# Attention scores from split queries and keys, exponentials two quarters wide, and copies shared out by step

### Which function is being tuned?

```python
h = relu(layernorm(x))
x = x + graph_attention(adj, h, W, attn)            # 2048 x 256, all rows on every core
h = relu(layernorm(x))
# the second layer, for the core's own 256 rows
hs, ht = layer_norm(h) * scale + bias, layer_norm(h_target) * scale + bias
q = (ht @ Wq + bq).reshape(T, 8, 32) / sqrt(32)
k = (hs @ Wk + bk).reshape(S, 8, 32)
v = (hs @ Wv + bv).reshape(S, 8, 32)
logits = einsum('thd,shd->hts', q, k)
logits = where(adj != 0, logits, -1e30)
probs = softmax(logits, axis=-1)
ctx = einsum('hts,shd->thd', probs, v).reshape(T, 256)
ht = layer_norm(ht + ctx @ Wo + bo) * scale + bias
out = x + ht + gelu(ht @ W1) @ W2                   # W1 256 x 1024, W2 1024 x 256
```

### What does the change do?

Queries and keys are split into fp32r parts by GpSimd (`split_queries`, `split_keys`), and from round 4 on a round's scores are three products per head, high by high, high by low, low by high, summed in PSUM; rounds 0 to 3 stay in float32. The order of the products is part by part, the four heads in a row. The ring holds pairs of chunks side by side, six chunks instead of five, so that ScalarE takes the exponentials of two rounds (1024 columns) in one instruction. The copies of transposes are dealt out by the step: ScalarE takes 2, 3, 4 and 1 of four, by the step's number modulo four, instead of two in every step, and the order of its work follows. Some buffers are laid out elsewhere.

```diff
--- before.py
+++ after.py
@@ -65,7 +65,7 @@
 ADJ_SLOTS = 3
 POST = 9
 
-PAST_EARLY = 810
+PAST_EARLY = 842
 CH = 4
 BLK = NT // CH
 UNITS = HEADS * TT
@@ -75,7 +75,8 @@
 QUADS = UNITS // QUAD
 ROUNDS = UNITS
 LEAD_ROUNDS = 5
-CHUNKS_KEPT = 5
+CHUNKS_KEPT = 6
+PAST_RING = 5120
 TURN_BANKS = 3
 LAST_SCORED = ROUNDS - LEAD_ROUNDS
 
@@ -128,7 +129,7 @@
         wo, shift_masked = sb("wo", [P, KC, D]), sb("shift_masked", [P, TT, D])
         last_rows = sb("last_rows", [P, 4, D])
         ln2s, ln2b, bor, bvr = (last_rows[:, i, :] for i in range(4))
-        sums, sum_all = sb("sums", [P, QUADS, QUAD, CH]), sb("sum_all", [P, TT, HEADS])
+        sums, sum_all = sb("sums", [P, QUADS, QUAD, 2]), sb("sum_all", [P, TT, HEADS])
         past_early = sb("past_early", [P, PAST_EARLY])
         whole_weights = ExitStack()
         key_value = sb("key_value", [P, 2, KC, D], scope=whole_weights)
@@ -158,9 +159,16 @@
         graph.close()
 
 
-        ring = sb("ring", [P, CHUNKS_KEPT, QUAD, BANK])
+        scores_kept = ExitStack()
+        ring = sb("ring", [P, CHUNKS_KEPT // 2, QUAD, WIDE], scope=scores_kept)
+        scores_kept.close()
+        hidden = sb("hidden", [P, TT, HID])
+        hidden_a, hidden_b = (sb(n, [P, MC, ROWS], F32R) for n in ("hidden_a", "hidden_b"))
+        post_a, post_b = (sb(n, [P, KC, ROWS], F32R) for n in ("post_a", "post_b"))
+        past_ring = sb("past_ring", [P, PAST_RING])
+        key_a, key_b = (sb(n, [P, KC, N], F32R) for n in ("key_a", "key_b"))
         probs = sb("probs", [P, 2, QUAD, BANK])
-        hidden = sb("hidden", [P, TT, HID])
+        query_a, query_b = (sb(n, [P, KC, ROWS], F32R) for n in ("query_a", "query_b"))
         post, summed, contextTT, final = (sb(n, [P, TT, D]) for n in ("post", "summed", "contextTT", "final"))
 
         whole = ExitStack()
@@ -168,8 +176,6 @@
         whole.close()
         w1_b, w2_b = sb("w1_b", [P, KC, HID], F32R), sb("w2_b", [P, MC, D], F32R)
         w1_a, w2_a = sb("w1_a", [P, KC, HID], F32R), sb("w2_a", [P, MC, D], F32R)
-        hidden_a, hidden_b = (sb(n, [P, MC, ROWS], F32R) for n in ("hidden_a", "hidden_b"))
-        post_a, post_b = (sb(n, [P, KC, ROWS], F32R) for n in ("post_a", "post_b"))
 
 
         pq = ps("pq", [P, 2, WIDE])
@@ -199,6 +205,8 @@
 
         W_spread, W_lifted, W_high, W_low, weight_parts_made = sems("W_spread W_lifted W_high W_low weight_parts_made")
 
+        K_query_high, K_query_low, K_high, K_low = sems("K_query_high K_query_low K_high K_low")
+
         C_qk, C_least, C_probs, C_T, C_copied_act, C_copied_dve, C_av, C_contextT, C_turned, C_recip, C_ctx = sems(
             "C_qk C_least C_probs C_T C_copied_act C_copied_dve C_av C_contextT C_turned C_recip C_ctx")
 
@@ -247,11 +255,23 @@
 
         def copied_by_act(n):
 
-            return (0, 2) if n < LAST_SCORED else (0,)
+            if n == 0:
+                return (2, 3)
+            if n < LAST_SCORED:
+                return ((1, 3), (0, 2, 3), (0, 1, 2, 3), (0,))[n % CH]
+            return ((), (3,), (3,), (0, 2), (0, 2))[n - LAST_SCORED]
 
         def copied_by_dve(n):
 
-            return (1, 3) if n < LAST_SCORED else (1, 2, 3)
+            return tuple(i for i in range(QUAD) if i not in copied_by_act(n))
+
+        def chunk(n, i):
+
+            return ring[:, n // 2 % (CHUNKS_KEPT // 2), i, n % 2 * BANK:(n % 2 + 1) * BANK]
+
+        def split_pieces(m, r):
+
+            return (1 - m) * CH + r + 1
 
         def act_copies(n, i):
 
@@ -411,7 +431,29 @@
                 pool.tensor_tensor(part_b, whole, part_a.bitcast(F32), ALU.subtract).then_inc(weight_parts_made, 1)
 
 
+            def split_queries():
+
+                pool.wait_ge(Q_whole, KC)
+                pool.wait_ge(B_T, PARTS * NT)
+                pool.wait_ge(B_av, PARTS * NT)
+                pool.tensor_scalar(flat(query_a[:]), flat(queryT[:]), 1.0, None, ALU.mult).then_inc(K_query_high, 1)
+                pool.wait_ge(K_query_high, 1)
+                pool.tensor_tensor(flat(query_b[:]), flat(queryT[:]), flat(query_a[:]).bitcast(F32), ALU.subtract).then_inc(K_query_low, 1)
+
+            def split_keys(m, r):
+
+                at = slice(r * BANK, (r + 1) * BANK)
+                pool.wait_ge(E_key, KC * ((r + 1) * BLK // 2 - 1) + m + 1)
+                pool.tensor_scalar(key_a[:, m, at], keyT[:, m, at], 1.0, None, ALU.mult).then_inc(K_high, 1)
+                pool.wait_ge(K_high, split_pieces(m, r))
+                pool.tensor_tensor(key_b[:, m, at], keyT[:, m, at], key_a[:, m, at].bitcast(F32), ALU.subtract).then_inc(K_low, 1)
+
+            split_queries()
+            for r in range(CH):
+                split_keys(1, r)
             stage_d_adds()
+            for r in range(CH):
+                split_keys(0, r)
             for piece in range(8):
                 weight_parts(piece)
 
@@ -579,7 +621,7 @@
 
             def turn_probs(n, i):
                 if step(n):
-                    pe.wait_ge(C_probs, place(n, i))
+                    pe.wait_ge(C_probs, place(n // 2, i))
                     wait_turn_bank(pe, n, i)
                     if n > CH and n % CH == 2 and i == 0:
                         pe.wait_ge(C_ctx, 2 * (n // CH) - 1)
@@ -588,7 +630,7 @@
                         if i == TURN_BANKS - 1:
                             pe.wait_ge(E_value, PAIRS)
                     for k in range(BLK):
-                        last = turn(turn_bank(n, i)[:, k * P:(k + 1) * P], ring[:, n % CHUNKS_KEPT, i, k * P:(k + 1) * P])
+                        last = turn(turn_bank(n, i)[:, k * P:(k + 1) * P], chunk(n, i)[:, k * P:(k + 1) * P])
                     last.then_inc(C_T, 1)
 
             def turn_context(q):
@@ -617,7 +659,21 @@
                         pe.matmul(score_bank(i), queryT[here, m, t * P:(t + 1) * P], keyT[here, m, r * BANK:(r + 1) * BANK], start=True, stop=True).then_inc(C_qk, 1)
 
             def score_round(n):
-                score_heads(n, range(QUAD))
+
+                if LEAD_ROUNDS - 1 <= n < ROUNDS:
+                    q, r = divmod(n, CH)
+                    t, m = divmod(q, KC)
+                    pe.wait_ge(K_query_low, 1)
+                    pe.wait_ge(K_low, split_pieces(m, r))
+                    pe.wait_ge(C_least, n * QUAD)
+                    products = [(query_a, key_a), (query_a, key_b), (query_b, key_a)]
+                    for j, (query, key) in enumerate(products):
+                        for i in range(QUAD):
+                            here = slice(i * HD, (i + 1) * HD)
+                            last = pe.matmul(score_bank(i), query[here, m, t * P:(t + 1) * P], key[here, m, r * BANK:(r + 1) * BANK],
+                                             start=(j == 0), stop=(j == len(products) - 1))
+                            if j == len(products) - 1:
+                                last.then_inc(C_qk, 1)
 
             def weigh_values(n):
 
@@ -675,11 +731,11 @@
                 else:
                     project_values((s - 4) // 2)
 
-            score_round(0)
+            score_heads(0, range(QUAD))
             weigh(NT - 1, 1)
             turn_rows(NT - 2)
             project_values(LAST - 1)
-            score_round(1)
+            score_heads(1, range(QUAD))
             pe.wait_ge(E_bent, NT - 1)
             pe.wait_ge(E_straight, NT - 1)
             keep_warm(pa[:, 0, 0:D], 4)
@@ -752,10 +808,9 @@
                 return last
 
             turn_probs(0, 0)
-            turn_probs(0, 1)
             score_round(LEAD_ROUNDS - 1)
-            turn_probs(0, 2)
-            turn_probs(0, 3)
+            for i in range(1, QUAD):
+                turn_probs(0, i)
             score_round(LEAD_ROUNDS)
 
             for n in C_STEPS:
@@ -990,15 +1045,14 @@
             copy_keys(LAST)
 
 
-            def exponentiate(n, i):
-                if step(n):
-                    q, c = divmod(n, CH)
-                    slot = q % 2 * QUAD + i
-                    if c == 0:
-                        act.wait_ge(C_least, place(n + CH - 1, i))
-                    here = ring[:, n % CHUNKS_KEPT, i, :]
-                    act.activation(here, here, ACT.Exp, bias=least[:, slot, CH - 1:CH], scale=-1.0,
-                                   accum_out=sums[:, q, i, c:c + 1]).then_inc(C_probs, 1)
+            def exponentiate(pair, i):
+                if pair < ROUNDS // 2:
+                    q, half = divmod(pair, 2)
+                    if half == 0:
+                        act.wait_ge(C_least, place(q * CH + CH - 1, i))
+                    here = ring[:, pair % (CHUNKS_KEPT // 2), i, :]
+                    act.activation(here, here, ACT.Exp, bias=least[:, q % 2 * QUAD + i, CH - 1:CH], scale=-1.0,
+                                   accum_out=sums[:, q, i, half:half + 1]).then_inc(C_probs, 1)
 
             def copy_turned(n, i):
                 if step(n) and i in copied_by_act(n):
@@ -1032,27 +1086,38 @@
             exponentiate(0, 0)
             exponentiate(0, 1)
             copy_values(LAST)
```

(51 more changed lines are left out.)

### What did one profiled run look like?

How to read it: one execution, slowest core, us unless ns; L and a number is a source line. 1 busy time by engine, 2 the same in 40 slices (tenths; PEclk the granted TensorE clock), 3 DMA queues, 4 the chain that set the end, 5 groups by cost and what they waited for, 6 DMA issues and landing times.

```text
span 288.0 us, 6463 instructions; the slowest of 8 cores (285.1 to 288.0 us)
## 1 busy us (share of the span) xinstructions
PE 272.8 (95%) x2418; PEld 237.3 (82%) x2418; DVE 242.8 (84%) x538; ACT 217.2 (75%) x390; POOL 72.0 (25%) x109
## 2 busy tenths in 40 slices
PE   7899988999999999999999999999699899999886
PEld 6588868889999999999999999866466665778675
DVE  3788999999999989899898966788899999969332
ACT  3355599897988898888988996235989899897441
POOL 3123000431233203321133113142079930002020
PEclk9799999999999999999999999999999999999999
DMA  7997384662422443234323000000710000000001
GB/s 141 265 341 276 132 258 142 185 248 80 159 99 76 164 166 117 85 129 167 146 65 119 0 2 2 0 1 2 256 39 2 1 2 2 0 3 3 2 0 39
DMA packets 7649, 28.22 MB, mean 98 GB/s; under 512 B 1089, under 2 KB 3649, under 8 KB 5058
## 3 DMA queue, kind: packets, MB, share of 16 engines
q1 hardware_dynamic: 7618, 27.80, 29.0%
HBM read 27.54 MB, written 0.26 MB: 97 GB/s over the span
## 4 chain that ended last, share of the span: by engine, by line
PE 71%; DVE 14%; ACT 6%; issue 5%; POOL 2%; DVEq 0%; POOLq 0%
PE pa L526 27%; PE pq L430 8%; PE pq L617 7%; PE pt L430 6%; PE pa L634 4%; PE pt L558 4%; PE pt L572 4%; PE pa L578 3%; ACT ring L1000 3%; DVE ring L1234 2%; PE pa L750 2%; PE pq L459 2%; PE pa L430 2%; DVE edge_mask L1116 2%; DVE edge L1138 2%
## 5 line engine op out<-in xcount | busy, mean ns | idle before, releaser
L526 PE MATMUL pa<-proj_a,weight_a 128*128 128x256 f32 x256 | 74.9, 293 | 1.0 <-DVE weight_b L1145 0.7
L526 PE MATMUL pa<-proj_a,weight_b 128*128 128x256 f32 x256 | 72.4, 283 | 0.0
L526 PE MATMUL pa<-proj_b,weight_a 128*128 128x256 f32 x256 | 72.4, 283 | 0.0
L526 PEld LDWEIGHTS pa<-proj_a,weight_a 128*128 128x128 f32 x256 | 48.7, 190 | 3.3 <-issue 3.2
L526 PEld LDWEIGHTS pa<-proj_b,weight_a 128*128 128x128 f32 x256 | 48.8, 191 | 0.0
L526 PEld LDWEIGHTS pa<-proj_a,weight_b 128*128 128x128 f32 x256 | 48.7, 190 | 0.0
L1000 ACT ACTIVATE ring<-ring,least 128x512 f32<-128x512 f32 x64 | 45.7, 719 | 1.4 <-DVE least L1234 1.4
L1145 DVE TENSOR_TENSOR weight_b<-pq,weight_a 128x1024 fp32r<-128x1024 f32 x32 | 39.1, 1223 | 6.0 <-ACT weight_a L858 5.7
L385 POOL TENSOR_TENSOR brstd<-own_var,minus_half 128x1 f32<-128x1 f32 x16 | 8.8, 549 | 126.0 <-DVE own_var L1176 126.0
L430 PE MATMUL pq<-ident,edge 128*128 128x128 f32 x256 | 33.4, 273 | 2.5 <-ACT edge L879 1.4
L1234 DVE CUSTOM_DVE_ANT_0 ring<-pq,mask,least 128x512 f32<-128x512 f32 x48 | 33.2, 746 | 2.1 <-PE pq L617 1.7
(11 more groups left out here) (183 smaller groups left out, 533.5 us busy)
## 6 DMA issues: line engine op xcount, KB each, us to landing
adj_in<-in_adj SPq DMA_DIRECT2D x18, 1024.0 KB, 6.0
x_tile<-in_x SPq DMA_DIRECT2D x16, 128.0 KB, 3.2
w<-in_W SPq DMA_DIRECT2D x2, 1024.0 KB, 8.1
x_in_rows<-in_x SPq DMA_DIRECT2D x3, 512.0 KB, 8.4
x_in_rows<-in_x SPq DMA_DIRECT2D x2, 256.0 KB, 3.0
key_value<-in_Wkv SPq DMA_DIRECT2D x1, 512.0 KB, 9.7
last_rows<-in_late_rows SPq DMA_DIRECT2D x1, 512.0 KB, 6.5
w<-in_W SPq DMA_DIRECT2D x1, 256.0 KB, 5.3
```

Source lines behind the costliest of these rows:

```text
L526: last = pe.matmul(pa[:, t % 2, 0:D], weights[:, h, k * P:(k + 1) * P], rows[:, j, :], start=(j == 0 and i == 0), stop=(j == NT - 1 and i ...
```

### How long did it take before?

| | before |
|---|---|
| median of the runs | 289.8 us |
| the profiled execution's own time | 289.77 us |
| span of its slowest core | 288.0 us (all cores 285.1 to 288.0) |
| TensorE, VectorE, ScalarE, GpSimd busy | 95%, 84%, 75%, 25% of the span |
| rounds of attention, first scores to last value product | 183.4 to 268.0 us |
| busy in 209 to 223 us (14 us): TensorE, VectorE, ScalarE, GpSimd | 14.00, 13.62, 12.48, 12.23 us |
| busy in 251 to 262 us (11 us): the same | 10.73, 8.16, 10.72, 0.21 us |
| ScalarE copy of a transpose, 128x512, mean | 0.58 us |
| GpSimd, high and low part of a 128x512 block of weights | 1.50 and 1.28 us |
| granted clock of TensorE, that core | 0.993 of full speed |

### Did it help?

Slower: a run takes 1.6% more time than it did.

The kernel after takes 294.6 us (median of 4 runs, 294.08 to 294.76) against 289.8 us before (median of 3, 289.53 to 290.04; a fourth run of 310.49 us fell in the chip's slower state and is not counted). The ratio is 1.0163, with an interval of 1.0143 to 1.0183. Forecast were 285.5 us and a range of 281.5 to 289.5: the kernel became slower where a small gain was forecast. The profiled execution took 294.57 us.

A forecast was written before the change was run, and what follows sets the result against it. VectorE was taken to set the distance of scoring rounds, with TensorE waiting. Gains of 2.1 us from copies, 0.5 at the start and 1.7 after the last masks sum to 4.3 us less: 285.5 us, range 281.5 to 289.5.

The forecast's parts named there:

- What bounds the stage: Scoring rounds 5 to 14: VectorE's masks and copies, about 4.0 us plus context work, set the 4.30 us distance; TensorE waits.
- The scores: Scoring rounds: about 0.77 us against 1.07 to 1.14 us; the 0.3 us lies beside VectorE, so little gain.
- Overlap of the row quarters: Split scores: three one-pass waves of 512 columns on four overlapping quarters, about 0.77 us.
- The way to slower that was named: Quarters don't overlap: twelve products take 3.1 us, 2 us more in eleven rounds, about 308 us; no chance of its own.
- Wide exponentials: ScalarE: one of 1024 columns takes about 1.15 us where two took 1.4; some 2 us saved per quad, spent on copies.
- Copies: VectorE in rounds 1 to 10: 13 copies instead of 20, 4.5 us less, of which 2.1 us counted as gain.
- Start and tail: 0.5 us gained at the start; 1.7 us after the last masks, where ScalarE alone ends the chain.
- GpSimd: GpSimd's splits, some 2.8 us per block, end ahead of each round that needs them.

### Why was the prediction wrong?

The main cause of the measured outcome is the new order of ScalarE's and VectorE's work on the exponentials and transposes, not the scores: the split scores alone make the kernel 288.9 us, the whole change 294.6, and the whole change with float32 scores 296.2. In a plain round TensorE never waits, so every wait that is put on it adds to the time. The new order puts waits ahead of the fourth transpose of a step (the step transposes, copies and weighs one round's exponentials), and the next round's scores stand behind that transpose in TensorE's order.

In the step that opens a quad of four rounds, the fourth transpose waits for two things that end together. Its bank still holds head 0, which VectorE now copies behind the four masks of a round. And its exponential comes late, because ScalarE's exponentials of the quad's first two rounds now take 1.15 us each. TensorE stands for 1.38 us, and the round takes 5.38 us where it took 4.07. With heads 0 and 1 exchanged between the two engines in that step, as many copies on each as in the kernel after, the round fell to 4.22 us and the kernel took 292.0 us. With the copies put back as before it took 292.3 us. With the first exponentials of a quad cut to 512 columns, their other half left out, it took 292.8 us, and with both 288.9 us. TensorE's wait accounts for the round each time:

| kernel | first scores of rounds 8 and 9 apart | TensorE's wait for the fourth transpose or for the masks | rest |
|---|---|---|---|
| the whole change | 5.38 | 1.38 | 4.00 |
| copies put back as before | 4.44 | 0.45 | 3.99 |
| first exponentials cut short | 5.67 | 1.67 | 4.00 |
| one head exchanged | 4.22 | 0.25 | 3.97 |

Point by point:

- **What bounds the stage.** It was said that VectorE sets the distance of rounds by its work, four masks and two copies, about 4.0 us, that TensorE waits for it, and that rounds in which VectorE has no copies fall to TensorE's 3.7 us. The failed step is this one. A plain round is as long as TensorE's own work: 1.07 us of scores, 1.01 of value products and 1.99 of transposes, 4.07 us, before; 0.91 + 1.01 + 1.99 = 3.91 us with split scores. In the kernel after, a round in which VectorE is idle for 0.67 us takes the same 3.90 us, TensorE busy in all of it. So taking copies from VectorE gives back nothing in such a round, nor in the one that holds the work on the context: 4.76 us with split scores alone, 4.75 with the copies dealt anew as well. That VectorE's work (2.69 us of masks and 2 times 0.64 = 3.97 us) is nearly as long made the two hard to tell apart. The rounds at 208.78 and 247.49 us, read as 5 and 14, are rounds 6 and 15 of the kernel; the distance between them is the same.
- **The scores.** They were said to take about 0.77 us where the old ones took 1.07 to 1.14, and to gain nothing, since they lie beside VectorE. They take 0.91 us, and they are a term of TensorE's round. Alone they save 0.16 us per round, 1.75 us from round 4 to 15 (46.20 to 44.45 us, medians of the cores), and 0.9 us of the measured time. On the slowest core of the profiled execution these rounds took 46.20 us as before: it lost about 0.5 us to a lower granted clock at the start and about 1.2 us to two late sums on VectorE, told below.
- **Overlap of the row quarters.** The way to slower that was named, twelve products one after another and 308 us, did not happen. The four heads overlap. The Trainium skill, "TensorE: Matmul & The Clock Gate", Part 3 (Packing small matmuls), says that products on different row groups run at the same time; the trace agrees, with four products of 0.41 us each done in 0.41 us together.
- **Wide exponentials.** Their length was forecast at 1.15 us and measured at 1.151. The Trainium skill, "ScalarE: Activation LUTs", What ACT_TABLE_LOAD costs, gives about 280 ns and 0.833 ns per column for such an instruction, by estimate 1.13 us at 1024 columns; the trace is close, with 1.151 us. Their value was wrong. Before, each head of the opening round was ready 0.7 us after the one ahead of it; now it takes 1.15 us, as the second round's half is done with it though nobody needs it yet. Work of ScalarE fell by 8.9 us (45.7 to 36.8), and the plain rounds, which wait for none of it, gained nothing from that.
- **Copies.** 4.5 us less on VectorE, 2.1 of them to be kept, was the largest gain in the sum. It was counted engine by engine and step by step; the order within a step, which copy frees the bank that the next transpose needs, was left out. The assignment of head 0 in the steps that open a quad cost 2.6 us of the measured time. The number of copies costs less: where VectorE makes three in the step before, its masks start 1.5 us behind the first score in place of 1.00, and TensorE waits 0.25 us for them.
- **Start and tail.** Gains of 0.5 and 1.7 us were forecast; 2.0 and 0.9 us were lost. At the start the fourth head waits for its wide exponential, 1.82 us on TensorE; with those shortened the start is 8.11 in place of 9.86 us. On the two cores whose clock stayed at 1.000 the start is 9.11 us, so some 1.2 us of the loss is the wait and the rest the lower clock behind it. In the tail the kernel after gives all four copies of step 11 to VectorE, behind the masks of round 15, and TensorE waits 1.31 us for the first. Before, ScalarE's exponentials and copies were on the chain after the last masks, as forecast; after, the chain runs through TensorE, so what ScalarE saves there doesn't shorten it.
- **GpSimd.** That its splits of queries and keys come in time was right: from 195 us to the end TensorE shows no wait for GpSimd on the slowest core of the kernel after or of the kernel with split scores alone.

What stays open: how the loss in the tail divides between copies and exponentials (40.98 us with the copies put back, 39.84 with half of the first exponentials left out too, against 41.39), and the start of the kernel with the copies as before, whose order of copies differs. Nor was the place of ScalarE's copies among its exponentials varied by itself.

### What carries over to other kernels?

First find the engine that never waits in a plain round. Its own work is the length of the round; work taken from the others returns nothing, and an engine with slack can still hold it up. Where two engines hand small buffers to and fro, then draw who waits for whom, in program order and through which bank, before adding up the busy time of each. A copy that frees the bank the partner needs next should not stand behind the long work of its own engine, so share copies out by which bank is wanted first, not by number. Batching two instructions into one saves fixed cost but delivers its first half later: at the point where a consumer waits for that half, it costs. And where two causes end at the same moment, removing one alone may show nothing: short exponentials alone left the four rounds at 18.24 us, the copies alone brought them to 17.30, both together to 16.47.

### What did the runs show of the hardware?

TensorE's clock fell at the start of the rounds in six of the eight cores of the kernel after. The windows of its core 3 (us, busy us of TensorE, weight loads, VectorE, ScalarE and GpSimd, granted clock, DMA share, GB/s):

```profile
204.00:206.00 2.00, 0.54 (x4) 0.54 (x4) 1.17 (x3) 1.41 (x3) 1.92 (x3) 0.92 1.07 340
206.00:208.00 2.00, 2.00 (x15) 0.93 (x15) 0.00 (x0) 1.55 (x3) 1.92 (x3) 0.50 0.97 258
208.00:210.00 2.00, 2.00 (x13) 1.87 (x14) 1.98 (x5) 2.00 (x6) 1.92 (x2) 0.72 0.93 283
```

TensorE stood 1.82 us, then the granted clock was 0.50, 1.2 of 2.4 GHz, from 206 to 208 us. Rounds 4 to 6 took 9.88 us on this core, and 9.11 us on cores 5 and 6, whose clock stayed at 1.000; so here the lower clock cost 0.77 us on top of the wait. Cores 5 and 6 had stood as long, 1.81 us: the same wait is followed by the lower clock on some cores and not on others, and with split scores alone it fell on two cores behind a wait of 1.24 us and not on the others. The Trainium skill, "TensorE: Matmul & The Clock Gate", Part 1 (What's actually happening), tells of these two levels and that idling leads to the lower one; the trace agrees on the level, with 0.50 behind the wait on six cores, and shows that this wait alone does not decide it.

One short instruction of VectorE, a sum of two 128x128 tiles in SBUF, takes 0.29 us in most executions and up to 1.33 in others. The traces show where the longest come from. Core 5 of the kernel after, round 10:

```profile
228.40 1.29 POOL L431 TENSOR_TENSOR w_b<-w,w_a 128x512 fp32r<-128x512 f32 x1
228.55 1.29 DVE L1330 TENSOR_TENSOR context<-context,last_rows 128x128 f32<-128x128 f32 x1
```

Wherever this sum starts while GpSimd subtracts two tiles, 31 times in the eight kernels, it ends 0.15 us after GpSimd's instruction; on core 3 that took 0.50 us, as the subtraction was nearly over. In the other 225 it took 0.68 us at most and mostly 0.29. The instruction just ahead of it, of the same size but with one operand in PSUM, takes 0.28 to 0.29 us throughout. The round behind the late sum was 3.91 us on core 3 and 4.67 on core 5.
